# Delta attention of a two-layer decoder: helpers split into single operations, a new order on all engines, level scores in blocks of 32 tokens

### Which function is being tuned?

```python
q = short_conv(x @ Wq.T, conv_q); k = short_conv(x @ Wk.T, conv_k); v = short_conv(x @ Wv.T, conv_v)   # 4 taps, then silu
e = k @ Wsv.T - v                       # three sizes of e (L2, L1, cosine) feed two small MLPs
beta, amp = sigmoid(mlp_b(s)), mlp_a(s)
g = -exp(A_log) * softplus(k / max(|k|, 1e-12) * amp + dt_bias)
def step(S, inp):                       # for each token t of a sequence, S is keys x values
    S = S * exp(g_t)[..., None]
    delta = (v_t - k_t @ S) * b_t
    S = S + k_t[..., None] * delta[..., None, :]
    return S, (q_t * scale) @ S
o = o * rsqrt(mean(o * o) + 1e-5) * norm_w * sigmoid(x @ Wg1.T @ Wg2.T + bg2)
out = o @ Wo.T
```

### What was edited?

Each helper that held several operations is cut into single operations, each with its own wait: `taps` into `tap` (one of nine), `level_keys` into `keys`, `decayed`, `next_suffix`, `next_prefix`, `masked` into `masked`, `filled`, `turned_first`, `next_w` into `less` and `turned`, `features` into `roots_of`, `dots_of`, `denominator`, `inverse_denominator`, `cosines`, `cosine_feature`, `lengths`, `softplus_rest` into `softplus_kept` and `softplus_rest`, `decay_sizes` into `decay_sizes`, `decay_parts` and `decay_positive`, `guess_squares` into `error_squares`, `guess_squares`, `error_sizes`, `squares` into three. The arithmetic of these operations is the same. The four lists get another order. The products of levels 0 to 4 are made in blocks of 32 tokens; level 5 stays. One PSUM bank is set to zero once, since the blocks leave parts of it unwritten.

The diff, cut to the parts that change more than the order (a helper split in two, two of the four operations of a level, the added wait in `filled`, the products in blocks of 32):

```diff
                 dve.wait_ge(sems["masks_ready"], 1)
+                dve.wait_ge(sems["g1_ready"], GROUPS)
+                nc.vector.memset(ps_level[0], 0.0)
...
-                def softplus_rest(B):
+                def softplus_kept(B):
                     dve.wait_ge(sems["u_ready"], B.n)
                     nc.vector.tensor_scalar(rest, u, 1.0, -1.0, ALU.add, ALU.add).then_inc(sems["soft_ready"], 1)
+
+                def softplus_rest(B):
...
+                def next_suffix(C, l):
+                    s = 2 ** l
                     if l == 0:
                         dve.wait_ge(sems["decay_ready"], C.n)
                         wait_count(dve, sems["suf_ready"], C.n - 1)
                     else:
...
+                    total = upper(pre[:, :], s)[:, :, s - 1:s].to_broadcast([P, UT // (2 * s), s])
+                    nc.vector.tensor_tensor(lower(suf[:, :], s), lower(suf[:, :], s), total, ALU.mult).then_inc(sems["suf_step"], 1)
+
+                def next_prefix(C, l):
+                    s = 2 ** l
+                    dve.wait_ge(sems["kq_ready"], nth(C, LEVELS, l + 1))
+                    dve.wait_ge(sems["suf_step"], nth(C, LEVELS - 1, l + 1))
+                    total = lower(pre[:, :], s)[:, :, s - 1:s].to_broadcast([P, UT // (2 * s), s])
+                    nc.vector.tensor_tensor(upper(pre[:, :], s), upper(pre[:, :], s), total, ALU.mult).then_inc(sems["pre_step"], 1)
...
+                def filled(C, l):
+                    dve.wait_ge(sems["level_ps"], nth(C, LEVELS, l // 2 * 2 + 2))
...
                         dve.wait_ge(sems["filled"], nth(C, LEVELS, l))
+                    dve.sem_inc(sems["dve_held"], 1)
...
                     pe.wait_ge(sems["kq_ready"], nth(u, LEVELS, l + 1))
                     stationary = qkv[u.i][:, KEY, :] if l == 0 else ks[:, l - 1, :]
...
-                        rows, j = half_rows(b)
+                    for j in range(4):
                         at = l % 2 * 4 * S + j * S
-                        last = nc.tensor.matmul(ps_level[l // 2 % 2][rows, at:at + S], stationary[:, b * S:(b + 1) * S], kq[:, l, :, b, :], start=True, stop=True)
+                        if l < LEVELS - 1:
+                            for r in range(4):
+                                b, part = 2 * j + r // 2, slice(r % 2 * (HALF // 2), (r % 2 + 1) * (HALF // 2))
+                                scores = ps_level[l // 2 % 2][quarter(r), at:at + S].rearrange("p (m n) -> p m n", m=2)
+                                last = nc.tensor.matmul(scores[:, :, part], stationary[:, j * P + r * HALF:j * P + (r + 1) * HALF], kq[:, l, :, b, part], start=True, stop=True)
+                        else:
+                            for b in (2 * j, 2 * j + 1):
+                                rows, _ = half_rows(b)
+                                last = nc.tensor.matmul(ps_level[l // 2 % 2][rows, at:at + S], stationary[:, b * S:(b + 1) * S], kq[:, l, :, b, :], start=True, stop=True)
                     last.then_inc(sems["level_ps"], 1)
```

More of the change, by code:

```diff
@@ L2370, in features @@
-                    step.close()
-                    if E:
-                        norm_part(B, E, 3)
+                    pool.wait_ge(sems["feat_ready"], nth(B, 4, 1))
+                    nc.gpsimd.tensor_tensor(small[B.i][:, S_LEN, :], radicand[:, :, R_K - F_L2], root[:, :, R_K], ALU.mult).then_inc(sems["lengths_ready"], 1)
                 def decay_scale(B):
@@ L2426, in pool_step @@
                         bring_gates(E)
+                    if A:
+                        bring_taps(A)
                     if C:
+                        decay_scale(C)
+                    if F:
+                        added(F, 0)
+                        added(F, 1)
+                    if B:
+                        own_product(B)
+                    if D:
+                        first_inverse(D)
+                    if C:
+                        unit_smalls(C)
                         add_positive(C)
@@ L2432, in pool_step @@
                         softplus_sum(C)
+                        scaled_masks(C)
+                    if D:
+                        keep_smalls(D)
+                    if C:
                         own_scores(C)
+                    if B:
+                        roots_of(B)
+                        denominator(B)
+                        dots_of(B)
+                        inverse_denominator(B)
+                    if E:
+                        norm_part(B, E, 0)
+                    if B:
+                        cosines(B)
+                        cosine_feature(B)
+                    if E:
+                        norm_part(B, E, 1)
+                        norm_part(B, E, 2)
+                    if B:
+                        lengths(B)
+                    if E:
+                        norm_part(B, E, 3)
                     if D:
                         scaled_queries(D)
-                    if B:
-                        own_product(B)
-                    if C:
-                        unit_smalls(C)
-                        scaled_masks(C)
-                    if B:
-                        features(B, E)
-                    if E and not B:
-                        for k in range(NORMS + 1):
-                            norm_part(B, E, k)
                 run_units(pool, pool_step)
@@ L2598, in vector_step @@
                         masked(D, 5)
+                    if B:
+                        errors(B)
+                    if C:
+                        softplus_kept(C)
+                    if A:
+                        tap(A, KEY, 1, 1)
                     if E:
@@ L2603, in vector_step @@
                     if A:
-                        taps(A, KEY, 1)
-                    if B:
-                        errors(B)
+                        tap(A, KEY, 1, 2)
+                        tap(A, KEY, 1, 3)
                     if D:
-                        next_w(D, 1)
+                        less(D, 1)
+                        turned(D, 1)
                     if C:
-                        level_keys(C, 0)
-                        level_keys(C, 1)
-                        level_keys(C, 2)
+                        next_suffix(C, 0)
+                        decayed(C, 0)
+                        keys(C, 1)
+                        next_prefix(C, 0)
+                    if A:
+                        tap(A, VALUE, 2, 1)
+                    if C:
+                        next_suffix(C, 1)
+                        decayed(C, 1)
+                    if D:
+                        filled(D, 5)
+                        less(D, 2)
+                    if C:
+                        next_prefix(C, 1)
+                        keys(C, 2)
+                    if A:
+                        tap(A, VALUE, 2, 2)
                     if E and not B:
@@ L2638, in vector_step @@
                     if C:
+                        masked(C, 2)
                         masked(C, 3)
+                        filled(C, 2)
+                        filled(C, 3)
+                        masked(C, 4)
+                        filled(C, 4)
+                        turned_first(C)
                     if D:
-                        next_w(D, 5)
-                    if C:
-                        masked(C, 4)
+                        less(D, 5)
                 run_units(dve, vector_step)
@@ L3034, in tensor_step @@
                     if D:
[L3035 removed]
+                        product_t(D, 2)
                     if B:
                         turn_sums(B)
+                    if E and not B:
+                        output_squares(E)
+                    if D:
+                        product_x(D, 2)
+                    if A:
+                        projection(A, QUERY, 3)
+                    if C:
+                        level_product(C, 0)
+                    if D:
+                        product_t(D, 3)
                     if C:
                         level_product(C, 1)
[L3040 to L3043 removed]
+                        level_product(C, 2)
                     if D:
```

321 lines of the change are left out of this document (171 added, 150 removed).

### Where does the old version spend its time?

How to read it: one execution, slowest core, us unless ns; L and a number is a source line. 1 busy time by engine, 2 the same in 40 slices (tenths; PEclk the granted TensorE clock), 3 DMA queues, 4 the chain that set the end, 5 groups by cost and what they waited for, 6 DMA issues and landing times. The chain is left out here.

```text
span 6818.1 us, 198567 instructions
## 1 busy us (share of the span) xinstructions
PE 5675.2 (83%) x67832; PEld 3928.4 (58%) x67833; DVE 5205.6 (76%) x11007; ACT 3437.5 (50%) x7228; POOL 3491.6 (51%) x5415
## 2 busy tenths in 40 slices
PE   5878999888458889898898988989889889688583
PEld 4757888655235555555555555555555555577342
DVE  6966777652358898888888898988988898555564
ACT  2324444312136566666666666666666566476121
POOL 2320000030337777877778787787777777400303
PEclk9989999899779999999999999999999999898697
DMA  1000000112310000000000000000000000001213
GB/s 35 0 17 6 5 5 5 38 41 83 90 29 15 16 13 16 14 16 16 13 16 16 13 16 13 16 16 13 16 13 16 16 13 14 12 13 61 78 63 103
DMA packets 137621, 172.73 MB, mean 25 GB/s; under 512 B 29104, under 2 KB 112144, under 8 KB 136720
## 3 DMA queue, kind: packets, MB, share of 16 engines
q1 hardware_dynamic: 125200, 137.43, 6.6%
q0 software_dynamic: 12288, 33.57, 1.6%
HBM read 128.74 MB, written 42.21 MB: 25 GB/s over the span
## 5 line engine op out<-in xcount | busy, mean ns | idle before, releaser
L2957 PE MATMUL d_ps_tx<-d_W,d_NT 64*64 64x64 f32 x10240 | 458.6, 230 | 260.5 <-DVE d_W L2573 223.7
L1589 POOL MEMSET m_earlier<- 128x64 f32 x2 | 0.3, 152 | 1263.5 <-POOLq L3106 1263.5
L2526 DVE TENSOR_TENSOR d_kq<-d_qkv,d_pre 128x512 f32<-128x512 f32 x768 | 542.7, 707 | 121.0 <-ACT d_pre L2756 121.0
L2957 PEld LDWEIGHTS d_ps_tx<-d_W,d_NT 64*64 64x64 f32 x10240 | 374.9, 140 | 435.6 <-issue 427.2
L2492 DVE SCALAR_TENSOR_TENSOR d_y<-d_ps_kv,d_head,d_y 128x504 f32<-128x504 f32 (+2 forms) x768 | 558.4, 727 | 52.0 <-ACT d_y L2705 33.7
L2967 PEld LDWEIGHTS d_ps_tx<-d_T,d_W 64*64 64x64 f32 x10240 | 350.4, 135 | 374.9 <-issue 372.3
L2697 ACT COPY d_T<-d_ps_tx 128x128 f32<-128x128 f32 x640 | 165.6, 259 | 740.9 <-PE d_ps_tx L2957 740.9
L2877 PE MATMUL d_ps_kv<-d_xnT,d_wqkv 128*128 (+1 forms) x1024 | 504.9, 616 | 16.5 <-DVE d_y L2492 9.0
L2351 POOL TENSOR_TENSOR d_roots<-d_radicand,d_power 128x20 f32<-128x20 f32 x128 | 458.7, 3583 | 10.0
L2967 PE MATMUL d_ps_tx<-d_T,d_W 64*64 64x64 f32 x10240 | 438.3, 225 | 2.2 <-ACT d_T L2697 2.2
L1629 POOL DMA_INDIRECT m_xn<-m_rows_out,m_homes x128 | 121.4, 948 | 595.8 <-DMA m_rows_out<-m_ye 557.4
(11 more groups left out here) (462 smaller groups left out, 15862.9 us busy)
## 6 DMA issues: line engine op xcount, KB each, us to landing
d_wqkv<-in_d_wqkv SPq DMA_DIRECT2D x128, 384.0 KB, 3.1
m_xg<-m_rows_in SPq DMA_DIRECT2D x144, 128.0 KB, 2.0
m_rows_out<-m_ye SPq DMA_DIRECT2D x144, 128.0 KB, 1.7
b_ctx<-in_ctx SPq DMA_DIRECT2D x64, 128.0 KB, 2.0
d_wg<-in_d_wg SPq DMA_DIRECT2D x128, 64.0 KB, 2.6
x_sb<-in_x SPq DMA_DIRECT2D x8, 512.0 KB, 7.4
m_wgu<-in_m_wgu SPq DMA_DIRECT2D x2, 2048.0 KB
out<-x_sb SPq DMA_DIRECT2D x8, 512.0 KB, 3.5
```

The source lines that it names most:

```text
L2526: nc.vector.tensor_tensor(dst, src, by, ALU.mult).then_inc(sems["kq_ready"], 1)
L2957: last = nc.tensor.matmul(ps_t[rows, j * S:(j + 1) * S], NT[rows, l - 1, j, :], lower_first(W[i][rows, 0, j, :], 2 ** l), start=True, stop ...
```

### What were the times without the change?

| | us |
|---|---|
| median of three runs | 6828.59 |
| profiled execution | 6820.04 |
| its span, first to last instruction | 6818.1 |
| PE busy (matmul) | 5675.2 (83%) |
| DVE busy | 5205.6 (76%) |
| ACT busy | 3437.5 (50%) |
| POOL busy | 3491.6 (51%) |

### What was predicted before the run?

DVE's list, turning as one loop in delta attention, was taken to set the 30.42 us unit; 10.55 + 16.9 + 0.15 gave 27.6, saving 2.82 x 127 = 358 us, hence 6470 us; range 6370 to 6690.

### Did it help?

Run time went down by 5.6%.

The changed kernel takes 6450.9 us (median of 4 runs, 6410.9 to 6468.0) against 6830.0 before: 0.944 of the time, 95% interval 0.939 to 0.949. The forecast was 6470. Its profiled execution, the one that all its rows are from, spans 6462.7 us. The four executions lie 57 us apart, those of the kernel before 11.

What follows compares the result with a forecast made beforehand.

Steps and rivals of the forecast that it cites:

- z to `d_pre`: First part of DVE's loop, from z until `d_pre` is there: grows from 8.85 to 10.55 us a unit.
- DVE from the decay to z: Second part of DVE's loop, first `d_kq` to next z: falls from 21.80 to 16.9 us a unit.
- The lock: DVE operations stretched beside long POOL ones: 2.23 us a unit goes, 0.65 comes back from `scaled_masks` and `own_scores`.
- The wait of 1.43 and the clock: DVE's wait for the inverse's third product, behind a query projection slowed by PE's low clock: all 1.43 us gone.
- The links: DVE operations directly behind what they need cost 0.11 us each; 17 removed a unit, 1.9 us.
- The 0.5 for `masked` and z and the 0.15 for extra waits: Costs added per unit: 0.5 us for late first `masked` and z, 0.15 for split operations' waits and semaphore counts.
- the rival in which everything overlaps: No lock and no waits in delta attention: 26.3 us a unit, 6305 us; chance 9%.
- Level products: PE's levels 0 to 4 in blocks of 32: 0.65 us a level against 0.69, taken as nothing gained or lost.
- POOL and ACT: A second loop through POOL's features and `spread` to z: 27.15 us, first feature 13.8 us after z.
- The third table load: On ACT, the gate's Tanh behind the log table may bring another load of 1.28 us a unit; cost taken 0.
- I find no hole over 0.6 us, so I keep the clock up: PE's new queue, 26.5 us a unit, has no idle gap over 0.6 us, so its clock stays high.
- the gain goes back: Rival: the features' loop slips by 2.8 us under the lock and z waits: 6815 to 6842 us; chance 5%.

Runs made afterwards that it cites:

- the two runs on the decay: The order alone with POOL's two additions moved later and the softplus steps sooner: 6656.4 us; the same with ACT's decay ahead of two squares: 6518.4 us.
- The early product: The kernel before with one POOL line moved, `own_product` ahead of `add_positive`: 6557.8 us, 0.962 of before.
- the order alone: The changed kernel with the products of all levels in blocks of 64: 6408.6 us, 0.938 of before.
- the padded version: The order alone plus eight rewriting matmuls of four columns in each of levels 0 to 4: 6687.6 us, 0.979 of before.

### Why was the prediction right, step by step?

- **z to `d_pre`: 10.55 forecast, 10.47 measured** to the first operation that reads it, which is `d_suf` now. The first `d_kq`, named among the signs at 10 to 11, comes behind it at 11.25. The exponent behind the table load was put at 3.1 after z and starts at 3.09; the 1.1 for the end of the silus in it came out (1.17), but the rows that it was put down from give 0.4 and 0.7. The squares ahead of the decay are what ACT does until then. The step that ACT's queue "is the later one now" is what the two runs on the decay show.
- **DVE from the decay to z: 16.9 forecast, 16.27 measured.** The next four points are its terms.
- **The lock** (a DVE operation stretches beside a long POOL one). Forecast: 2.23 away, 0.65 back. The first `d_suf` loses 0.45 to `own_scores`, nothing else in the run is long. The early product shows the old lock to be real: what moved on POOL moved the long operation on DVE. One reading was loose: the first `d_kq` of before, 0.86, ends 0.55 after a POOL operation of 0.61, not 0.3 after a long one.
- **The wait of 1.43 and the clock.** Gone, as taken; but not by the query projection's new place alone. Moving one product did it in the old order too, so two terms of the sum were one cause. Their sum is not far off for that: 1.08 + 1.43 = 2.51 were priced for what that move ended, 2.35 us a unit came in the median.
- **The links.** 0.11 each holds. Whether 17 of them made 1.9 no run isolates.
- **The 0.5 for `masked` and z and the 0.15 for extra waits.** Not paid: DVE waits for z 2.9 us in 2000, and its run is packed. These two terms were over-sized, the first only by way of the blocks: with the order alone z does wait 0.35. Without them 27.6 is 26.95; measured is 26.73 where nothing stalls, between the forecast's band and the rival in which everything overlaps (26.3).
- **Level products.** 0.46 for the 0.65 taken, near the lower bound of 0.44: (0.46 - 0.20) / 31 = 8.4 ns a record. By the Trainium skill's floor of about 25 ns (TensorE: Matmul & The Clock Gate, "Wait — 56ns, not 53.3ns?") it would be 1.0, an estimate; this trace disagrees, and the measurement decides. The forecast put the gain at nothing; it is the 0.27 us a unit of z's wait.
- **POOL and ACT.** The first feature comes 13.64 us after z (13.8 forecast). POOL waits 2.59 for it. `spread` ends at 3033.64 + 0.65 = 3034.29 and z starts at 3034.33, so the second loop closes in 26.7 with next to no slack; 27.15 was 0.4 too long. With the order alone, where z waits for `spread`, it is this loop that paces: 27.00. The third table load came and was hidden.
- **`softplus_kept`** (from 3011.34) runs beside `first_inverse` (from 3010.60) now; its line over the span (ns min/median/max) after and before:

```profile
L2526 DVE TENSOR_SCALAR d_sumsT<-d_u x128: 416/797/837, 2014.9 to 5489.9; 128x512 f32<-128x512 f32 x128
```

```profile
L2503 DVE TENSOR_SCALAR d_sumsT<-d_u x128: 406/427/430, 1990.3 to 5853.7; 128x512 f32<-128x512 f32 x128
```

It nearly doubled. That agrees with the Trainium skill (SBUF — State Buffer, "Who interferes with whom"), which counts this form among those that can meet the lock; the squares covered it.
- **What failed:** "I find no hole over 0.6 us, so I keep the clock up". At ten turns PE stood 4 to 5 us and came back at half pace: 62 us, 0.5 us a unit in the mean. No row of before had such a hole, and the step looked for waits between engines only, not for what a longer loop body may cost at its turn. With 0.15 from the loop's entry and the first units it made up for most of the terms that were too large: 26.73 + 0.64 = 27.37 against 27.6.

So 6470 against 6451 rests on a right mechanism and on two errors of opposite sign; that they cancel so nearly is luck. None of the rivals came; "the gain goes back" did in part, in another place.

### What carries over to other kernels?

Look at what runs beside an instruction that is long in one place and short in all others: moving one POOL product out from beside DVE's run gave 70% of this change's gain (269 of 379 us). A faster form of matmul is worth little where PE doesn't pace (0.27 of 27 us here), and it may cost if it adds to a loop's body; try it on one or two steps first. When a time comes out as forecast, compare the terms all the same.

### What did the runs show of the hardware?

- PE stalls of 4 to 5 us at a loop's turn. Each brings nine packets of instruction DMA, two of them while PE stands and the rest over that turn; the turns looked at around it bring none. The counts of whole executions fit: the padded version, with as many records and no stall, has 84 packets, and 84 and nine for each of 4, 10, 15 and 17 long turns are the 120, 174, 219 and 237 of the table. It looks as if the loop's body were fetched anew in a long turn and stood ready in all others; that is argued, not shown. The stalls came in four of the five versions with 78,072 matmul records, in none with 76,024 or fewer. Why at some turns only, and why not in the padded version, stays open.
- Matmuls of 32 keys and 32 columns in four column groups follow each other every 8.4 ns. Matmuls of 64 keys by 64 columns in two groups take (0.69 - 0.23) / 15 = 31 ns, and those of the padded run, half of them with four columns only, 29 ns: (1.13 - 0.24) / 31 of level 0. The columns saved bought next to nothing there; narrower blocks did. Each of the padded run's short matmuls stands right behind a long one in the same group, which may be why; no run parts that.
- The lock works on both sides: POOL's additions took 1.50 and 1.72 us in DVE's run, 1.28 elsewhere.
